# A fused two-layer transformer block on one core: one mask product moved into the delay search, one group of transposes moved behind two groups of matmuls

**Profile.** The page is one execution under the profiler, slowest core; times in us unless marked ns, Lnnn a source line. Parts: engine busy times, 40 slices in busy tenths (PEclk is TensorE's granted clock), DMA queues, the critical chain, the costliest instruction groups (busy, mean ns, idle before and its releaser), DMA issues.

```text
span 423.9 us, 7343 instructions
## 1 busy us (share of the span) xinstructions
PE 389.0 (92%) x2647; PEld 279.0 (66%) x2647; DVE 324.9 (77%) x728; ACT 211.5 (50%) x589; POOL 74.9 (18%) x99
## 2 busy tenths in 40 slices
PE   6887889999999999999999999999999899989872
PEld 3335666787678776877687678767886687655441
DVE  2857895899789978997899879987998686644511
ACT  5646511656175617471738164816571436486431
POOL 1276644100110011001100110011000310100243
PEclk9999999999999999999999999999999999999997
DMA  8865400020002001200110011101000580011251
GB/s 290 298 199 193 124 2 25 2 75 2 25 26 77 1 16 35 76 1 2 49 67 10 0 51 32 46 0 51 4 24 15 153 328 4 25 27 39 87 175 49
DMA packets 19107, 28.65 MB, mean 68 GB/s; under 512 B 1664, under 2 KB 10880, under 8 KB 19072
## 3 DMA queue, kind: packets, MB, share of 16 engines
q1 hardware_dynamic: 9552, 17.50, 12.1%
q0 software_dynamic: 1552, 6.42, 4.4%
q10 hardware_dynamic: 7968, 4.26, 3.5%
HBM read 22.02 MB, written 6.29 MB: 67 GB/s over the span
## 4 chain that ended last, share of the span: by engine, by line
PE 44%; DVE 34%; ACT 12%; issue 8%; POOL 1%; ACTq 0%; DVEq 0%; POOLq 0%
PE bank L834 9%; PE bank L718 7%; PE bank L781 6%; PE bank L814 5%; DVE ffn L1213 3%; PE bank L776 3%; ACT probs_all L590 3%; DVE eq L1198 2%; DVE kmax L1203 2%; PE bank L740 2%; DVE eq L1205 2%; DVE work L1129 2%; DVE bmax L1196 2%; PE bank L936 2%; DVE work L1141 2%
## 5 line engine op out<-in xcount | busy, mean ns | idle before, releaser
L590 ACT ACTIVATE probs_all<-bank,nsmax 128x128 f32<-128x128 f32 x128 | 45.3, 386 | 27.0 <-DVE nsmax L1234 27.0
L425 POOL TENSOR_TENSOR vare<-mv,eps 128x1 f32<-128x1 f32 x32 | 7.3, 229 | 288.3 <-DVE mv L1118 288.3
L553 ACT ACTIVATE hT_hi<-bank 128x512 fp32r<-128x512 f32 (+1 forms) x32 | 17.4, 545 | 75.3 <-PE bank L718 75.3
L834 PE MATMUL bank<-w_hi,hT_hi 128*128 128x512 f32 x112 | 35.6, 433 | 0.8 <-ACT hT_hi L553 0.6
L814 PE MATMUL bank<-w_hi,x1T_hi 128*128 128x512 f32 (+1 forms) x128 | 34.6, 392 | 0.3 <-DVE x1T_lo L1266 0.3
L834 PE MATMUL bank<-w_hi,hT_lo 128*128 128x512 f32 x112 | 31.4, 396 | 0.0
L814 PE MATMUL bank<-w_hi,x1T_lo 128*128 128x512 f32 (+1 forms) x128 | 31.3, 366 | 0.0
L834 PE MATMUL bank<-w_lo,hT_hi 128*128 128x512 f32 x112 | 31.3, 395 | 0.0
L814 PE MATMUL bank<-w_lo,x1T_hi 128*128 128x512 f32 (+1 forms) x128 | 31.2, 365 | 0.0
L781 PE MATMUL bank<-work,inv 128*128 128x512 f32 x64 | 28.9, 594 | 0.5 <-DVE work L1167 0.5
L590 ACT ACTIVATION_READ_ACCUMULATOR probs_all<-bank,nsmax 128x1 f32 x128 | 28.9, 225 | 0.0
(11 more groups left out here) (155 smaller groups left out, 866.7 us busy)
## 6 DMA issues: line engine op xcount, KB each, us to landing
probs_all<-in_w SPq DMA_DIRECT2D x8, 512.0 KB, 3.8
scratch<-probs_all ACTq DMA_DIRECT2D x14, 256.0 KB, 2.3
ctx_in<-in_ctx SPq DMA_DIRECT2D x8, 256.0 KB, 3.2
x_and_x<-in_x SPq DMA_DIRECT2D x8, 256.0 KB, 3.4
q_and_va<-in_ctx_t SPq DMA_DIRECT2D x8, 256.0 KB, 2.6
x_and_x2n<-in_w SPq DMA_DIRECT2D x3, 512.0 KB, 5.7
q_and_va<-in_w SPq DMA_DIRECT2D x3, 512.0 KB, 3.6
probs_all<-in_c2r SPq DMA_DIRECT2D x2, 448.0 KB, 7.0
```

The lines of the kernel that those rows point to most:

```text
L553: act.activation(hT_hi[:, 0:n], bank[4][:, 0:n], ACT.Copy).then_inc(b_hT.sem, 1)
L590: e = act.activation(pr[:, k % 2, r, :], score_bank(k, s)[:, r * P:(r + 1) * P], ACT.Exp, bias=nsmax[:, r, k:k + 1], accum_out=sums[:, r, ...
L834: m = pe.matmul(bank[7][:], x[:, k * P:(k + 1) * P], w[:, k0 // P + k, :], start=q == 0 and j == 0, stop=q == nq - 1 and j == len(passes) - 1)
```

**Timings so far.**

- median of 3 runs: 426.83 us (425.9 to 426.9)
- the profiled execution's own time: 425.76 us
- its span: 423.9 us
- mean granted TensorE clock: 0.994 of full speed
- TensorE matmul busy: 389.0 us, 92% of the span
- VectorE busy: 324.9 us, 77%
- ScalarE busy: 211.5 us, 50%
- GpSimd busy: 74.9 us, 18%
- chain that ended last: PE 44%, DVE 34%, ACT 12%, issue 8%

**Task.**

```python
x = x + tanh(g_xattn[0]) * autocorrelation(layernorm(x), ctx, ctx)   # 8 heads, 9 best delays per channel
x = x + tanh(g_ffn[0])   * sparse_ffn(layernorm(x), c1, c2, w1, w2t) # 1792 hidden, 1 of each 32 kept
x = x + tanh(g_xattn[1]) * latent_attention(layernorm(x), ctx, ...)  # 16 heads, scores of 128 x 128
x = x + tanh(g_ffn[1])   * head_ffn(x, up, down, perm)               # per-head MLP on permuted columns

# autocorrelation: corr = ifft(fft(q) * conj(fft(k))); w, idx = top_k(corr, 9); softmax(w);
#                  out = sum over i of w_i * v[min(idx_i + pos, L - 1)]
# sparse_ffn: inter = x @ c1.T @ c2.T; of each block of 32 the position with the largest inter is kept;
#             out = relu(x @ w1[kept].T) @ w2t[kept]
```

**Patch.** On VectorE the search is cut into two functions. In the step t = 1 the mask product of the second FFN chunk now stands between them; in the other steps they are called one right after the other. On TensorE the transposes of the third chunk now come after the weight coefficients and the attended values, in every step that has them.

```diff
@@ TensorE, step @@
                     probs_T(3, sc)
-                if b:
-                    hidden_T(2, sb_)
                 if a:
                     weight_coefficients(sa)
                 if c:
                     attended(sc)
                 if b:
+                    hidden_T(2, sb_)
                     hidden(3, sb_)
@@ VectorE @@
-            def top_nine(s):
+            def top_eight(s):
 
                 dve.wait_ge(*a_corr.upto(s))
...
                 dve.tensor_scalar(nmx[:], mx[:, :, 0], -1.0, None, ALU.mult).then_inc(a_nmx.sem, 1)
+
+            def top_nine(s):
+
                 for n in range(CT):
                     m = dve.match_replace(cut[:, n, :], mx[:, n, :], corr[:, n, :], NEG)
@@ VectorE, step @@
                 if a and t != 1:
+                    top_eight(sa)
                     top_nine(sa)
                 if b:
                     hidden_low(0, sb_)
                 if t == 1:
+                    top_eight(sa)
+                if b:
+                    masked_hidden(1, sb_)
+                if t == 1:
                     top_nine(sa)
-                if b:
-                    masked_hidden(1, sb_)
```

More of the change, by code:

```diff
@@ L1333, in step @@
                 if t == 1:
-                    top_nine(sa)
+                    top_eight(sa)
                 if b:
                     masked_hidden(1, sb_)
+                if t == 1:
+                    top_nine(sa)
                 if c:
```

**Effect.** Run time went down by 1.0%.

The changed kernel took 422.26 us (421.17 to 423.04, 4 runs) against 426.87 us (425.9 to 426.98, 4 runs) before: ratio 0.990, 95% interval 0.988 to 0.993, 4.6 us shorter. The profiled execution took 421.17 us with a span of 419.4 us, 4.5 us under the span before, at the same mean granted clock of 0.994. In later runs the kernel before took 426.16 us (13 runs) and 426.66 us (7 runs), so the gain on the medians is 3.9 to 4.6 us.

A forecast was written before the change was run, and what follows sets the result against it. TensorE, busy 92% of the span, was taken to bound the kernel in these steps. Second step 1.5, steps three to eight 2.2, ninth step -0.4: 3.3 us shorter, from 426.8 to 423.5 us, range 422.0 to 425.8.

The forecast's parts named there:

- steps three to eight: TensorE: each loses a wait of about 0.39 us ahead of the third chunk's transposes; 2.2 us for six, all taken.
- The second step: Split search lets the second chunk's mask product start near 46.4; VectorE wins about 1.1 us; 1.5 us expected from this step.
- The ninth step: No coefficients there; attended values, already waiting 0.25 us for the last probabilities, lose the covering transposes: costs 0.4 us.
- The way to a slower kernel: Weights' copy falls behind two probability copies; six steps wait about 0.9 us each: about 428.8 us; slower given 0.03.
- the copy's slack: ScalarE has transposed weights ready at 274.02, before TensorE reaches the coefficients at about 274.25: only 0.23 us of slack.

**Why the prediction was right, and which terms were mis-sized.**

The forecast was 423.5 us, faster by 3.3 us; the kernel took 422.26 us, 4.6 us faster (ratio 0.990, 0.988 to 0.993).

- **The main cause.** It was forecast that steps three to eight each lose the one wait of TensorE ahead of the third chunk's transposes, since the weight coefficients, ready in time, fill it. That is what happened: those six steps are 3.35 us shorter in the trace, most of the measured gain, and with the TensorE reordering alone they were 3.39 us shorter (the whole kernel 423.51 against 426.16 us).
- **The term that was too small.** The six waits were put at the idle time that the profile lists, 0.39 us each and 2.2 us in all. They were worth 0.56 us each. From the start of one group of transposes to the start of the next work was 1.43 us with the stop and 0.87 to 0.90 us without it. In those traces one transpose lasts 0.27 us (eight of them 1.04 us) and the next starts 0.11 us after it; the idle column counts from the modelled end of the last, so a stop also costs 0.16 us of overlap that the column doesn't show. The Trainium skill, "TensorE: Matmul & The Clock Gate", section "Step-by-step: what each phase is for", says that the drain of one matmul overlaps the fill of the next in a stream; the trace agrees, with these 0.16 us. With the mask product merely made ready 0.5 us sooner and the order left alone, the six steps lost 2.91 us (0.49 each). So most of the surplus belongs to the stop and not to the new order; 0.07 us a step belongs to the place behind the attended values. Why that place gives it isn't settled.
- **The second step: too large.** 1.5 us was forecast, a figure that the prediction did not add up from its waits; 1.08 us was measured. The cut of the search did what was forecast for the second chunk (its mask product at 46.01, in a trace that starts 0.41 us early, where 46.4 was forecast; TensorE's 1.44 us of idle gone), and VectorE was 1.2 us ahead behind it, where 1.1 us was forecast. But it was only 0.7 us ahead at the third chunk and the mix products: one of its operations, SBUF to SBUF, took 1.16 in place of 0.68 us, because it now ran beside GpSimd's split of a weight piece (with that split moved it took 0.68 us again). TensorE, early, then waited anew: 0.42 us for the mask, 0.69 us for the copy of the transposed weights, 0.40 us for the mix products. By the listed waits 2.91 us went and 1.51 us came, 1.4 us in all; where the other 0.3 us stayed, the runs leave open.
- **The ninth step: right.** 0.4 us was forecast as its cost, since nothing there covers the copy of the last probabilities; the stretch from it on grew by 0.34 us, the wait from 0.25 to 0.69 us. With the transposes put between coefficients and attended values, that came back (89.69 against 90.04 us), but the six middle steps grew by 0.36 us together, and the kernel took 422.16 us, the same.
- **The way to a slower kernel did not come, but it was nearer than thought.** That way was that ScalarE's copy of the transposed weights would fall behind two copies of probabilities, so that each of the six steps would wait about 0.9 us; the copy's slack was put at 0.23 us. In a middle step of the changed kernel ScalarE's copy of them starts at 269.72 us, ahead of the two copies of probabilities, and ends at 270.32 us; the coefficients start at 270.39 us, 0.87 us behind the start of the probabilities' transposes, without a wait:

```profile
269.72 0.60 ACT L536 ACTIVATE work<-bank 128x512 f32<-128x512 f32 x1
270.21 1.08 ACT L597 ACTIVATE probs_all<-bank 128x512 f32<-128x512 f32 x2
```

The slack was 0.07 us: it too had been counted to the modelled end of the last transpose, 0.16 us after the place where the next matmul can start.

- **The sum.** By steps, -1.08 - 3.35 + 0.34 is -4.1 us, where 3.3 was forecast: 1.1 us more in the six steps, 0.4 us less in the second. That the total came out as near as it did is in part luck, since these two errors have opposite signs. Another 0.4 us of the two profiled spans lies ahead of all that was changed. Between the medians the gain was 4.6 us in the first comparison and 3.9 us against 13 later runs of the kernel before, so the step-by-step sum lies within the scatter of such comparisons.

**What to carry to other kernels.**

A wait inside a dense TensorE stream can be worth more than the idle column says: read it from start to start (here 0.56 us where 0.39 us was listed). To hide a late operand, put work whose own inputs are ready ahead of it, and look at every step of the loop for the one that lacks that work: here the ninth. When an engine is moved earlier beside another that shares its way to memory, look for operations that take longer there than in the other steps of the loop, before counting its gain; moving the neighbour may cost more than it gives (here 1.17 us for a step).

**What the runs showed of the hardware that was not expected.**

- **VectorE held by GpSimd.** Some VectorE operations that begin while GpSimd's split of 2.4 us is under way end only 0.1 to 0.5 us after that split. Those with two SBUF operands took 1.16 us for 0.68, 2.09 us for 0.42 and 1.09 us for the 0.29 us that the same operation takes in the middle steps. The negation of the maxima between the two halves of the search, four values wide and with one SBUF operand, took 1.14 us in the second step, in both kernels, and 0.17 us in every other; it ended when the first of three splits did. In the changed kernel (two second-step rows, each with its middle-step row behind it):

```profile
44.95 1.14 DVE L1138 TENSOR_SCALAR nmx<-mx 128x4 f32<-128x4 f32 x1
257.02 0.17 DVE L1138 TENSOR_SCALAR nmx<-mx 128x4 f32<-128x4 f32 x1
...
58.02 1.09 DVE L1203 TENSOR_TENSOR key<-eq,desc 128x256 bf16<-128x256 bf16 x1
271.71 0.29 DVE L1203 TENSOR_TENSOR key<-eq,desc 128x256 bf16<-128x256 bf16 x1
```

So 1.0 us and 0.8 us of this toll were in the second step already before the change, and the change added the 0.48 us of the third (the first two are read from the traces alone; no run freed them of their split). Reductions beside the same splits kept their durations (the reduction over the cut correlations 0.69 us), and so did the search's passes over the correlations (0.27 us each). The Trainium skill, "SBUF — State Buffer", section "Who interferes with whom", says that a VectorE instruction with two SBUF inputs contends with a GpSimd instruction that reads SBUF, and that the order of issue decides which of the two is held up; the trace agrees, with 2.09 us for an operation that began behind the split.

- **The granted clock.** With the search cut and TensorE's order left as it was, TensorE stood idle 1.74 us in the second step of the profiled execution, and within that wait the clock fell from 1.00 to 0.50, for about 3.5 us. With the wait of 1.47 us in the kernel before, and with the same stretch filled by the coefficients in the changed kernel, the granted clock stayed at 1.00. The wait's length alone does not tell when it falls: in the profiled execution of the kernel with the mask product made ready sooner, the clock was at 0.50 from about 377 to 390.6 us, where TensorE's listed waits (0.74 and 0.69 us) were hardly other than those of the kernel before in the same place (0.73 and 0.86 us), where it stayed at 1.00. That stretch to the end took 95.1 us in place of 89.7. Of ten runs of the kernel with only the search cut, five, at a mean clock of 0.994, were some 3 us shorter than three at 0.984.
